# Eight-core transformer layer: one over the softmax sums as exp(-ln(sum)) on ScalarE, with PSUM split three banks to one

**Trace summary.** The page is one execution under the profiler, slowest core; times in us unless marked ns, Lnnn a source line. Parts: engine busy times, 40 slices in busy tenths (PEclk is TensorE's granted clock), DMA queues, the critical chain, the costliest instruction groups (busy, mean ns, idle before and its releaser), DMA issues.

```text
span 3800.7 us, 35951 instructions; the slowest of 8 cores (3760.1 to 3800.7 us)
## 1 busy us (share of the span) xinstructions
PE 2700.4 (71%) x11590; PEld 1113.1 (29%) x11824; DVE 1293.5 (34%) x2443; ACT 557.0 (15%) x814; POOL 566.7 (15%) x1077
## 2 busy tenths in 40 slices
PE   5656677766665666656875776677577798996898
PEld 2222222222222222222322332233233343443443
DVE  0222200001112222226655655665665311212347
ACT  0000000000000000002332342233233200000335
POOL 3222333333333323220000000000000000000000
PEclk9888889898888888887987997898798898998999
DMA  9777789889877777770000000000000179766645
GB/s 143 107 103 116 116 129 137 130 135 139 133 113 115 117 112 115 113 116 13 1 1 1 1 1 1 1 1 1 1 1 1 23 156 191 167 135 162 184 145 229
DMA packets 183058, 342.57 MB, mean 90 GB/s; under 512 B 21088, under 2 KB 86880, under 8 KB 173408
## 3 DMA queue, kind: packets, MB, share of 16 engines
q0 software_dynamic: 154512, 252.25, 43.9%
q1 hardware_dynamic: 19152, 71.23, 5.3%
q10 hardware_dynamic: 9216, 16.78, 1.4%
HBM read 558.81 MB, written 33.55 MB: 156 GB/s over the span
## 4 chain that ended last, share of the span: by engine, by line
PE 48%; DMA 22%; DVE 16%; issue 8%; another core or an unknown queue 2%; POOL 1%; ACT 1%; DVEq 0%; SPq 0%; POOLq 0%; ACTq 0%
PE pw L555 10%; DMA wqt<-wqT 9%; PE pq L235 6%; DVE rz L431 6%; PE pk L139 5%; DMA wkvt<-wkT 5%; PE ps L321 4%; DMA wkvt<-wvT 4%; PE pso L362 4%; PE psz L364 4%; PE pst L351 3%; PE pB L802 3%; DVE Cm L398 3%; PE pst L345 3%
## 5 line engine op out<-in xcount | busy, mean ns | idle before, releaser
L139 PE MATMUL pk<-xbt,wkvt 128*128 128x512 bf16 x2006 | 512.8, 404 | 202.8 <-DMA wkvt<-wkT 87.0
L235 PE MATMUL pq<-xot,wqt 128*128 128x512 bf16 x2008 | 505.9, 399 | 181.4 <-DMA wqt<-wqT 148.4
L462 ACT ACTIVATE PT<-pst 128x512 bf16<-128x512 f32 x632 | 377.5, 597 | 804.0 <-PE pst L351 762.9
L555 PE MATMUL pw<-wring,Qfm 128*128 128x512 bf16 x2007 | 450.9, 385 | 26.4 <-DVE zst L567 17.3
L321 PE MATMUL ps<-KV,Qfm 128*128 128x512 bf16 (+1 forms) x633 | 239.3, 428 | 314.2 <-DVE Cm L398 295.8
L398 DVE TENSOR_REDUCE Cm<-ps 128x32 f32<-128x512 f32 (+1 forms) x640 | 382.2, 633 | 152.8 <-PE ps L321 135.5
L139 PEld LDWEIGHTS pk<-xbt,wkvt 128*128 128x128 bf16 x2048 | 195.3, 102 | 519.0 <-issue 349.4
L235 PEld LDWEIGHTS pq<-xot,wqt 128*128 128x128 bf16 x2048 | 193.7, 101 | 496.2 <-issue 324.1
L431 DVE RECIPROCAL rz<-psz 128x512 f32<-128x512 f32 x64 | 214.9, 3358 | 302.1 <-PE psz L364 302.0
L555 PEld LDWEIGHTS pw<-wring,Qfm 128*128 128x128 bf16 x2048 | 202.0, 99 | 275.2 <-issue 40.1
L532 POOL DMA_DIRECT2D wring<-woP x32 | 16.9, 529 | 1753.3 <-remote 1340.5
(11 more groups left out here) (103 smaller groups left out, 2174.0 us busy)
## 6 DMA issues: line engine op xcount, KB each, us to landing
xot<-xoT POOLq DMA_DIRECT2D x256, 256.0 KB, 5.4
xbt<-xbT POOLq DMA_DIRECT2D x256, 128.0 KB, 5.6
wkvt<-wkT POOLq DMA_DIRECT2D x128, 256.0 KB, 7.2
wkvt<-wvT POOLq DMA_DIRECT2D x128, 256.0 KB, 6.9
wqt<-wqT POOLq DMA_DIRECT2D x256, 128.0 KB, 6.4
wring<-woP POOLq DMA_DIRECT2D x32, 1024.0 KB, 9.4
wres<-xo ACTq DMA_DIRECT2D x64, 256.0 KB, 7.8
zscr<-zst SPq DMA_DIRECT2D x64, 256.0 KB, 7.6
```

Source lines behind the costliest of these rows:

```text
L139: ins = te.matmul(pk[kb][:], wkvt[b][:, kb * 128:(kb + 1) * 128], xbt[b][:], start=(ch == 0), stop=(ch == 31))
L235: ins = te.matmul(pq[ob * 2 + hf][:], wqt[b][:, ob * 128:(ob + 1) * 128], xot[b][:, hf * 512:(hf + 1) * 512], start=(ch == 0), stop=(ch == ...
L462: sc.activation(PT[r % 6][:], pst[r % 2][:], AF.Exp).then_inc(ex, 1)
L555: ins = te.matmul(pw[i][:], OB[:, h * OWN + i * 128: h * OWN + (i + 1) * 128], ring[:, p % 3, c, :], start=(h == 0), stop=(h == 31))
```

**Old kernel.**

| what | value |
|---|---|
| time, median of 3 (lowest to highest) | 3792.56 us (3780.37 to 3840.66) |
| profiled execution: its time, its span on the slowest core | 3802.31 us, 3800.7 us |
| busy over the span: PE, DVE, ACT | 71%, 34%, 15% |
| 2100 to 2300 us, in the attention: PE, DVE, ACT busy of 200 us | 152.52, 121.18, 72.77 us |
| granted TensorE clock in that stretch | 0.91 |

**Computes.**

```python
chunk_max = padded.reshape(b, N_HEADS, s, n_chunks, CHUNK).max(axis=-1)      # chunks of 16 keys
_, topk_idx = jax.lax.top_k(chunk_max, k_top)                                # 8 chunks
allowed = causal & (tok_mask | init_mask | recent_mask)                      # chosen, first 128, last 128
attn = jax.nn.softmax(jnp.where(allowed, scores, NEG), axis=-1)
out = jnp.einsum('bhqk,bhkd->bhqd', attn, v)
```

**Modification.** The sums' reciprocal moves from VectorE (`reciprocal`) to ScalarE (`Ln`, then `Exp` with scale -1, through two new buffers). ScalarE does it for step s-1 behind the first exp of step s; VectorE keeps the multiplication by it. `ps1` has three banks instead of two, and `psz` one instead of two, so that the first context matmul of step s also waits for `Ln` of step s-1. The waits of the pieces follow the third bank.

```diff
--- before.py
+++ after.py
@@ -275,8 +275,8 @@
 def stage_attn(nc, sem, Kfm, Vtm, Qfm, con, identb):
 
     sync, gp, vec, sc, te = nc.sync, nc.gpsimd, nc.vector, nc.scalar, nc.tensor
-    (clear, s1, cm, cb, t8d, mneg, forced, own, seld, md, mt, mtev, st, ex, av, zr, oev) = [
-        sem("a_" + n) for n in ("clear", "s1", "cm", "cb", "t8", "mneg", "forced", "own", "sel", "m", "mt", "mtev",
+    (clear, ln, s1, cm, cb, t8d, mneg, forced, own, seld, md, mt, mtev, st, ex, av, zr, oev) = [
+        sem("a_" + n) for n in ("clear", "ln", "s1", "cm", "cb", "t8", "mneg", "forced", "own", "sel", "m", "mt", "mtev",
                                 "st", "exp", "av", "zr", "oev")]
     steps = [(g, i if g % 2 == 0 else NUNIT - 1 - i) for g in range(NKV) for i in range(NUNIT)]
     NS = len(steps)
@@ -301,11 +301,12 @@
         M = [sb2(f"M{j}", [128, 4, 128], BF16) for j in range(2)]
         mT = [sb2(f"mT{j}", [128, 512], BF16) for j in range(2)]
         PT = [sb2(f"PT{j}", [128, 512], BF16) for j in range(6)]
-        rz = sb2("rz", [128, 512], F32)
-        ps1 = [s2.enter_context(nc.psum_tensor(f"ps1{j}", [128, 512], F32)) for j in range(2)]
+        lz = [sb2(f"lz{j}", [128, 512], F32) for j in range(2)]
+        rz = [sb2(f"rz{j}", [128, 512], F32) for j in range(2)]
+        ps1 = [s2.enter_context(nc.psum_tensor(f"ps1{j}", [128, 512], F32)) for j in range(3)]
         pst = [s2.enter_context(nc.psum_tensor(f"pst{j}", [128, 512], F32)) for j in range(2)]
         pso = [s2.enter_context(nc.psum_tensor(f"pso{j}", [128, 512], F32)) for j in range(2)]
-        psz = [s2.enter_context(nc.psum_tensor(f"psz{j}", [128, 512], F32)) for j in range(2)]
+        psz = s2.enter_context(nc.psum_tensor("psz", [128, 512], F32))
         Qv = Qfm[:].rearrange("p (h q) -> p h q", q=OWN)
 
         def pe_piece(s, k):
@@ -313,15 +314,15 @@
             g, i = steps[s]
             h, o, n = pieces[s][k]
             u = piece_end[s] - len(pieces[s]) + k + s
-            if k == 1 and s:
+            if k == 2 and s:
                 te.wait_ge(mtev, s)
-            elif u >= 2:
-                te.wait_ge(cm, piece_end[s] - len(pieces[s]) + max(k - 1, 0))
+            elif u >= 3:
+                te.wait_ge(cm, piece_end[s] - len(pieces[s]) + (k - 1 if k < 2 else k - 2))
             last = o + n == tiles[s] * 128
-            ins = te.matmul(ps1[u % 2][:, 0:n], Qv[:, 4 * g + h, i * 128:(i + 1) * 128],
+            ins = te.matmul(ps1[u % 3][:, 0:n], Qv[:, 4 * g + h, i * 128:(i + 1) * 128],
                             Kfm[:, g * S + o: g * S + o + n], start=True, stop=True)
             if last:
-                ins = te.matmul(ps1[u % 2][:, n - 128:n], identb[:], con["tri_qk"][:], start=False, stop=True,
+                ins = te.matmul(ps1[u % 3][:, n - 128:n], identb[:], con["tri_qk"][:], start=False, stop=True,
                                 skip_group_check=True)
             ins.then_inc(s1, 1)
 
@@ -331,7 +332,7 @@
             te.wait_ge(cm, piece_end[s])
             te.wait_ge(md, s + 1)
             for h in range(4):
-                ins = te.matmul(ps1[u % 2][:, h * 128:(h + 1) * 128], M[s % 2][:, h, :], identb[:],
+                ins = te.matmul(ps1[u % 3][:, h * 128:(h + 1) * 128], M[s % 2][:, h, :], identb[:],
                                 start=True, stop=True)
             ins.then_inc(mt, 1)
 
@@ -355,13 +356,15 @@
             g, i = steps[s]
             kt = slots[s][k][0]
             r = slot_end[s] - len(slots[s]) + k
-            if k == 0 and s >= 2:
-                te.wait_ge(oev, s - 1)
+            if k == 0 and s:
+                te.wait_ge(ln, s)
+                if s >= 2:
+                    te.wait_ge(oev, s - 1)
             te.wait_ge(ex, r + 1)
             first, last = k == 0, k == len(slots[s]) - 1
             te.matmul(pso[s % 2][:], Vtm[:, kt * 1024 + g * 128: kt * 1024 + (g + 1) * 128], PT[r % 6][:],
                       start=first, stop=last)
-            te.matmul(psz[s % 2][:], con["ones"][:], PT[r % 6][:], start=first, stop=last).then_inc(av, 1)
+            te.matmul(psz[:], con["ones"][:], PT[r % 6][:], start=first, stop=last).then_inc(av, 1)
 
         def pe():
             for k in range(len(pieces[0])):
@@ -396,7 +399,7 @@
                 if k == 0 and s >= 2:
                     vec.wait_ge(seld, s - 1)
                 vec.tensor_reduce(Cm[p][:, h, o // 16:(o + w) // 16],
-                                  ps1[u % 2][:, 0:w].rearrange("p (c k) -> p c k", k=16),
+                                  ps1[u % 3][:, 0:w].rearrange("p (c k) -> p c k", k=16),
                                   AX.X, ALU.max).then_inc(cm, 1)
             vec.wait_ge(cm, piece_end[s])
             vec.tensor_tensor(Cm[p][:, :, 0:8], Cm[p][:, :, 0:8], con["pad"][:], ALU.add).then_inc(cb, 1)
@@ -425,14 +428,11 @@
 
         def dve_norm(s):
             g, i = steps[s]
+            vec.wait_ge(zr, s + 1)
             vec.wait_ge(av, slot_end[s])
-            if s:
-                vec.wait_ge(oev, s)
-            vec.reciprocal(rz[:], psz[s % 2][:]).then_inc(zr, 1)
-            vec.wait_ge(zr, s + 1)
             vec.tensor_mul(Qv[:, 4 * g:4 * g + 4, i * 128:(i + 1) * 128],
                            pso[s % 2][:].rearrange("p (h q) -> p h q", q=128),
-                           rz[:].rearrange("p (h q) -> p h q", q=128)).then_inc(oev, 1)
+                           rz[s % 2][:].rearrange("p (h q) -> p h q", q=128)).then_inc(oev, 1)
 
         def dve():
             for j in range(2):
@@ -449,7 +449,16 @@
             if s >= 2:
                 sc.wait_ge(st, slot_end[s - 2])
             sc.wait_ge(mt, s + 1)
-            sc.copy(mT[s % 2][:], ps1[u % 2][:]).then_inc(mtev, 1)
+            sc.copy(mT[s % 2][:], ps1[u % 3][:]).then_inc(mtev, 1)
+
+        def act_inverse(s):
+
+            sc.wait_ge(av, slot_end[s])
+            if s >= 2:
+                sc.wait_ge(oev, s - 1)
+            sc.activation(lz[s % 2][:], psz[:], AF.Ln).then_inc(ln, 1)
+            sc.wait_ge(ln, s + 1)
+            sc.activation(rz[s % 2][:], lz[s % 2][:], AF.Exp, scale=-1.0).then_inc(zr, 1)
 
         def act():
             act_maskT(0)
@@ -460,8 +469,11 @@
                         sc.wait_ge(av, r - 5)
                     sc.wait_ge(st, r + 1)
                     sc.activation(PT[r % 6][:], pst[r % 2][:], AF.Exp).then_inc(ex, 1)
+                    if s and k == 0:
+                        act_inverse(s - 1)
                 if s + 1 < NS:
                     act_maskT(s + 1)
+            act_inverse(NS - 1)
 
         pe()
         dve()
```

**Estimate beforehand.** TensorE was taken to set the attention's pace, standing still for VectorE once in each step. 3793 us less 132 us of wait and 30 us for slower matmuls behind it gave about 3630 us, range 3570 to 3710.

**After the run.** The kernel now needs 5.4% less time.

The changed kernel took 3643.61 us as the median of four executions (3565.11 to 3720.38), against 3788.64 us before. In two of the four (3690.94 and 3720.38 us) the cores of one or both dies ran at a lower clock, and the ratio to the kernel before, here and for the experiments, leaves out such executions of either kernel: it is 0.9458, with a 95% interval of 0.9354 to 0.9562. That is some 205 us less (0.0542 x 3788.64), or about 3583 us. The profiled execution took 3565.11 us, with a span of 3563.6 us on its slowest core, core 2.

The account below looks back on a forecast made before the run.

Parts of the forecast that it names:

- The chain: At each step's turn in the attention: two ScalarE activations and handoffs, 1.6 to 1.8 us, replace 3.4 to 3.5; TensorE resumes 1.9 us earlier.
- Where it pays: In the attention, TensorE sets the pace but waits 295.8 us for VectorE's chunk maxima, nearly all at the turn of a step.
- The third bank: At each turn, it lets one more piece, 0.2 to 0.4 us, run ahead of TensorE's wait.
- The clock: Behind the wait, matmuls take 0.63 instead of 0.38 us; a shorter wait spares 0 to 80 us, put at 30.
- The sum: Over the attention's 63 turns, 63 x 2.1 = 132 us, plus 30 us behind the waits, off 3793 us: about 3630 us.
- The single bank of sums costs nothing: In the attention, one bank of sums costs nothing, as the logarithm ends while TensorE still waits for the maxima.
- The loss by table loads: In each step, two table loads of 1.283 us lengthen the chain by 2.6 us: about 3840 us; no separate chance given.
- The exps behind the inverse: In the attention, exps held up behind the inverse make TensorE wait in place of the maxima: about 3730 us; no separate chance.

**Why the prediction was right, point by point.**

The main cause: the chain of work that TensorE waits for at each of the 63 turns from step to step became 2.0 us shorter, because ScalarE takes 1.2 us for the inverse where VectorE took 3.36 us. With the inverse on ScalarE alone, and the banks of before, the attention fell from 1295.1 to 1136.7 us, 158 of the 220 us that the whole change gives; with three banks for the first scores and one for the sums, and the inverse left on VectorE, it fell by 44 us.

- **The chain.** The prediction had VectorE's reciprocal (3.36 us) replaced by two activations of 0.60 us and two handoffs, so that TensorE would go on 1.9 us earlier in each step. Measured at one turn: 3.07 us from the last sum to the next piece instead of 5.07, so 2.0 us. The activations took 0.597 and 0.629 us. Over all turns, TensorE's waits fell by 119 us with the inverse on ScalarE alone, 1.9 us for each. That step held, though by the prediction's own terms (1.6 to 1.8 us for 3.4 to 3.5 us) 1.9 us was the upper end.
- **Where it pays.** It was taken as a wait on the path and not as work of VectorE. Shown: with a whole reciprocal put back on VectorE where VectorE is idle, the attention stayed at 1073.9 us (1074.7 with the change alone); with 2.00 us put back into the chain, it rose to 1240.8 us.
- **The third bank.** It was put at 0.2 to 0.4 us in a turn, and 0.2 us, some 13 us in all, went into the sum. This term was too small: the new banks took 44 us off the attention by themselves, and 62 us on top of the ScalarE inverse (1136.7 to 1074.7 us). In TensorE's waits alone it took 28 us by itself (295.8 to 267.8 us) and 33 us on top of the inverse (176.5 to 143.8 us). What was missed is that it also takes away the small waits inside a step: TensorE waited 123 times before and 63 times with the new banks alone. The two parts together give 18 us more than the sum of each alone (220 against 158 and 44): some 5 us of these are wait and the others TensorE's busy time, which the bank cut by 28 us on top of the inverse and by 13 to 16 us alone. Why it spares more busy time once the chain is short was not isolated.
- **The clock.** 30 us were allowed for it, out of 0 to 80, on a loss put at 1.3 us in each step. The clock records show 379 us at 1.2 GHz in the attention before, 6.0 us for each turn, and 202 us after, 3.2 us for each. TensorE's matmuls were busy some 67 us less (922 to 925 us in the complete traces before, 855.77 us after), and with 2.00 us put back into the chain of the changed kernel 46 us came back. This term was too small as well.
- **The sum.** 132 us of wait and 30 us of clock were forecast, 162 us; measured in the attention were 152 us of wait and some 67 us of TensorE's busy time, which is nearly all of the 220 us. The kernel gained some 205 us by the ratio of 0.9458, which makes about 3583 us, in the range of 3570 to 3710 but near its lower end, as the two terms above were too small. That the median of all executions, 3643.61 us, lies only 14 us from the forecast of 3630 is luck.
- **The single bank of sums costs nothing.** As forecast: one context matmul waited for the logarithm, by 0.6 us, in the last step, where no pieces come ahead of it; at none of the turns before did one wait for it.
- **The loss by table loads did not come.** That `Ln` and `Exp` need different tables was the strongest case against, with two loads, 2.6 us, in each step. The trace after shows no table load in the attention; the 14 of the program are at the lines that had them before. The Trainium skill, "ScalarE: Activation LUTs", section "Table sets: the hidden batching unit", lists one set that holds both functions, `natural_log_exp_and_others`, with one load for ln followed by exp. The trace agrees, with 64 pairs and no load between them.
- **The exps behind the inverse did not hold TensorE up.** The lesser case against was that TensorE would wait for them in place of the maxima, which was put at 3730 us without a working. ScalarE was busy 481.59 us of the attention's 1074 us, its exps waited 495.6 us in all for TensorE, and TensorE waited 0.6 us in all for an exp.

**What to carry to other kernels.**

An engine that is idle for much of the time (VectorE for 40% of the attention, before) can still set the pace through one long instruction at a hand-over. What counts is the time from the waiting engine's last result to its next release: add that chain up instruction by instruction, and see whether an engine that is free then does a part of it faster. Before crediting a gain to less work on an engine, put the same work back where the engine is idle; if nothing is lost, it was the place and not the amount. A wait of TensorE should be priced with what follows it: here, an instruction of 2.00 us put back into the chain added 120.5 us of wait and 166.1 us of time.

**What the runs showed of the hardware.**

- The lower clock followed longer waits more often. With the long waits of before (up to 4.6 us at a turn) the clock records of core 6 show 63 stretches at 1.2 GHz that begin in the attention, with those of the change (up to 2.5 us) 44, and with an unused reciprocal of 2.00 us put into the chain of the changed kernel (waits of up to 4.5 us) 64; nearly all of them (58, 40 and 60) begin during the wait of a turn or within 1.4 us behind it. At one and the same turn, after the same wait of 2.43 us, the changed kernel took 0.63 us for a matmul soon after, and the same kernel with an unused reciprocal put where VectorE is idle 0.38 us: after the same wait the lower clock came in one run and not in the other.
- VectorE's reciprocal costs by its columns: 3.345 us for 128x512 and 2.003 us for 128x296, both f32 out of SBUF, that is 6.2 ns for each further column; out of PSUM 128x512 took 3.358 us. Taking the logarithm and then exp of its negative on ScalarE takes 0.60 and 0.63 us for 128x512.
